# Attention penalty of a four-layer graph network: TensorE turns only the missing edges, VectorE masks out the diagonal and multiplies

## The chip, the core and the metric

The kernel runs on one core of a Trainium2 chip. Five engines work side by side and meet at semaphores: TensorE (PE: matmuls and turns, its weight loads shown apart as PEld), VectorE (DVE), ScalarE (ACT), GpSimd (POOL) and SyncE (SP, which here issues DMAs). The metric is the device time of one execution in microseconds (us); lower is better.

## The reference, cut to what matters

Thirty-two graphs of 256 nodes with 128 features go through four layers one after the other: multi-head attention with a feed-forward part, a graph attention layer (gat1), a layer with four edge relations (rel), and another graph attention layer (gat3). The change touches only the mask of the first one:

```python
x, adj = ...                                   # (32, 256, 128) float32, (32, 256, 256) int32, 0 or 1
eye = jnp.eye(N, dtype=bool)[None]
allowed = (adj > 0) | (jnp.swapaxes(adj, 1, 2) > 0) | eye
scores = jnp.einsum('bhqd,bhkd->bhqk', q * scale, k)
scores = jnp.where(allowed[:, None], scores, -jnp.inf)
attn = jax.nn.softmax(scores, axis=-1)
```

A pair of nodes may attend if there is an edge in either direction, or if it is the diagonal. Where it may not, the kernel adds a penalty of -2^53 to the score.

## The kernel before

A graph's 256 nodes are T = 2 tiles of P = 128 rows, so an adjacency matrix is a tile of 128 partitions x 2 x 256 elements. The 32 graphs form a hand-written software pipeline: `beginning`, then an `iteration` that runs for t = 7 to 30, 24 times, and `ending`. Each engine has its own fixed list of steps, in which `at(n)` is the graph that is n places behind; the order on an engine is that of its list, and semaphores do the rest. In one iteration the steps on one engine therefore belong to up to nine graphs.

The steps round the change, in the order in which one graph meets them:

- `keep_adj` (POOL, L505) turns the integers of a graph into `adj_b`, bf16, in a ring of eight places.
- `edges` (DVE, L1466): one `tensor_scalar` makes `edge_b`, 1 where there is an edge, bf16, in a ring of two. Before it writes a place again it waits for `filled["adj_both"]`, that is, for the matmuls that read the place two graphs ago.
- `adj_both` (PE, L2179 to L2183): per row tile t it adds into one PSUM bank the edges themselves (identity as weights, 256 columns moving), the edges of the other direction (two blocks of 128 x 128 as weights, the identity moving, which turns them) and the identity once more for the diagonal. That is four matmuls for a t and eight for a graph, of 2 x (256 + 128 + 128 + 128) moving columns.
- `penalty0` (DVE, L1475): `pen0` = -2^53 where the sum in PSUM is 0, bf16, in a ring of four. It empties the bank.
- `max_chunk` (DVE, L1501) adds `pen0` to the scores and takes row maxima; `turned_chunk` (PE, L2244) adds it to the turned scores.

In the profile's names `pen0` is shown as `pen`, and all PSUM banks as `small`. Other steps that the text names: `adj_turned` (PE, L2343) turns a block of `adj_b`, `relations_back` (DVE, L1595) copies it out and frees the bank, and `probs("gat1")` (PE, L2112, `pr_gat`) writes the same bank next; `hidden` (ACT, L906) and `ffn_out` (PE, L2306) belong to the feed-forward part; `penalty` (DVE, L1569) and `masked_max` (DVE, L1582) to the graph attention layers, `rest_of_qk` (DVE, L1487) to the first one; L488 and L527 on POOL are a reciprocal root over 128 x 2 numbers and a sum over 128 x 256.

## Time and profile before

| What | us |
|---|---|
| median of 3 runs (865.51 to 866.31) | 865.57 |
| the profiled execution, its own time | 866.3 |
| its span in the trace | 864.5 |
| PE busy | 799.8 (93%) |
| ACT busy | 727.1 (84%) |
| DVE busy | 706.6 (82%) |
| POOL busy | 498.7 (58%) |

The span is what lies between the first and the last instruction; 1.8 us lie around it. The page cuts the span into 40 slices: PE stands at 9 tenths or more from the fifth slice to the 36th, DVE mostly at 8 or 9, and ACT at 9. The chain that ended last, followed back from the last instruction, is 84% PE, 5% DVE, 4% ACT. In the last 164 us (700 to 864) PE is busy for 127.4 us only, since the layers of the last graphs wait for each other. TensorE's granted clock is 1.00 in every stretch of 100 us up to 700, and 0.88 in the mean after it.

### The profile page before, as it was taken

What the parts mean: (1) busy time and instruction counts of PE and PEld (TensorE: products, weight loads), DVE (VectorE), ACT (ScalarE), POOL (GpSimd) and SP (SyncE); (2) the same over time, 40 slices, a digit from 0 to 9 for tenths busy, and PEclk for the clock granted to TensorE, in tenths of its full rate; (3) what the DMA queues carried; (4) which work ended last, traced back from release to release, by engine and by line L of the source; (5) the groups of instructions that cost most, each with busy time, mean ns of one, the idle gap of its engine ahead of it and who ended that gap; (6) DMA issues with size and microseconds to landing.
All of it is one profiled execution on the core that took longest, in us unless ns stands there. A gap on an engine that the chain in (4) does not pass through costs nothing.

```text
span 864.5 us, 23875 instructions
## 1 busy us (share of the span) xinstructions
PE 799.8 (93%) x6424; PEld 653.1 (76%) x6424; DVE 706.6 (82%) x3125; ACT 727.1 (84%) x1857; POOL 498.7 (58%) x1129
## 2 busy tenths in 40 slices
PE   3689999999999999999999999999999999998653
PEld 2456788888888888888888888888888888776442
DVE  3676888889989999888989899988889998856532
ACT  1157799999999999999999999999999999998642
POOL 3345666666666676666666666766666664445311
PEclk9999999999999999999999999999999999999785
DMA  4532332332333222232333322222323213000000
GB/s 104 147 100 77 75 65 71 63 81 82 80 82 74 63 76 68 65 78 65 81 81 81 82 64 77 73 69 64 78 67 93 69 57 75 2 8 8 7 7 12
DMA packets 91923, 57.66 MB, mean 67 GB/s; under 512 B 10896, under 2 KB 87696, under 8 KB 91792
## 3 DMA queue, kind: packets, MB, share of 16 engines
q1 hardware_dynamic: 90016, 55.29, 25.4%
q8 instruction: 54, 0.88, 0.5%
q10 hardware_dynamic: 1776, 0.85, 0.4%
q14 instruction: 77, 0.63, 0.3%
HBM read 39.07 MB, written 16.78 MB: 65 GB/s over the span
## 4 chain that ended last, share of the span: by engine, by line
PE 84%; DVE 5%; issue 5%; ACT 4%; POOL 1%; DMA 1%; SPq 0%; POOLq 0%; DVEq 0%; ACTq 0%
PE small L2112 13%; PE small L2387 10%; PE small L2306 7%; PE o_ps L2261 6%; PE small L2294 6%; PE small L2362 6%; PE s_ps L2216 6%; PE st_ps L2246 6%; PE st_ps L2244 6%; PE small L2193 4%; PE small L2320 3%; PE small L2363 3%; PE small L2203 2%; PE small L2283 2%; PE small L2179 1%
## 5 line engine op out<-in xcount | busy, mean ns | idle before, releaser
L1501 DVE CUSTOM_DVE_ANT_0 masked<-s_ps,pen 128x256 bf16<-128x256 f32 x512 | 191.3, 417 | 9.0 <-PE s_ps L2216 8.9
L863 ACT ACTIVATE pT<-st_ps 128x512 f32<-128x512 f32 x256 | 151.7, 613 | 18.7 <-PE st_ps L2246 18.5
L1617 DVE COPY_PREDICATED u_rel<-rel_is,small 128x512 f32<-128x512 uint16 x128 | 94.0, 735 | 21.1 <-PE small L2363 17.6
L2216 PE MATMUL s_ps<-ks,qs 96*128 96x256 bf16 x512 | 98.6, 278 | 1.1 <-DVE mx L1501 1.0
L2246 PE MATMUL st_ps<-qs,ks 98*128 98x256 bf16 x512 | 98.7, 273 | 0.0
L2244 PE MATMUL st_ps<-pen,identb 128*128 128x512 bf16 x256 | 97.8, 382 | 0.0
L2362 PE MATMUL small<-hT_rel,hTa 128*128 128x256 f32 x256 | 80.4, 396 | 1.0 <-ACT vals_gat L916 0.5
L2246 PEld LDWEIGHTS st_ps<-qs,ks 98*128 98x128 bf16 x512 | 50.6, 99 | 33.7 <-issue 0.8
L2387 PE MATMUL small<-vals_gat,prT_gat 128*128 128x129 f32 x512 | 72.7, 285 | 1.6 <-ACT prT_gat L975 1.6
L603 POOL TENSOR_TENSOR x<-u_elu,x 128x256 f32<-128x256 f32 x32 | 23.3, 728 | 82.4 <-DVE u_elu L1667 82.4
L2387 PEld LDWEIGHTS small<-vals_gat,prT_gat 128*128 128x128 f32 x512 | 63.2, 194 | 9.4 <-ACT prT_gat L975 8.6
L941 ACT ACTIVATE hTa<-hT_rel,rel_c 128x256 f32<-128x256 f32 x128 | 68.6, 543 | 0.1
L2294 PE MATMUL small<-x1T,w1T 128*128 128x256 f32 x256 | 67.7, 390 | 0.6 <-ACT u_gat L929 0.5
L964 ACT ACTIVATE pr_gat<-e_gat,nm_gat 128x256 f32<-128x256 f32 x128 | 61.7, 565 | 3.6 <-DVE nm_gat L1582 3.5
L2306 PE MATMUL small<-w2T,hid 128*128 128x128 f32 x512 | 64.5, 279 | 0.1
L2306 PEld LDWEIGHTS small<-w2T,hid 128*128 128x128 f32 x512 | 59.6, 192 | 4.4 <-ACT hid L906 3.9
L2261 PE MATMUL o_ps<-pT,v_aug 128*32 128x256 f32 x1024 | 61.9, 382 | 0.2 <-ACT pT L863 0.2
L2216 PEld LDWEIGHTS s_ps<-ks,qs 96*128 96x128 bf16 x512 | 49.7, 99 | 13.5 <-DVE mx L1501 4.6
L929 ACT ACTIVATE u_gat<-small,vals_gat 128x256 f32<-128x256 f32 x128 | 56.1, 512 | 4.0 <-PE small L2112 2.0
L815 ACT ACTIVATE y_ln<-r,shift_ln,rstd_ln 128x128 f32<-128x128 f32 x128 | 57.9, 517 | 1.9 <-POOL shift_ln L492 1.6
L815 ACT ACTIVATE y_gat<-x,shift_gat,rstd_gat 128x128 f32<-128x128 f32 x128 | 57.1, 509 | 2.2 <-POOL shift_gat L492 2.1
L906 ACT ACTIVATE hid<-small,b_c 128x256 f32<-128x256 f32 x128 | 55.4, 502 | 1.9 <-PE small L2294 1.7
(167 smaller groups left out, 2357.6 us busy)
## 6 DMA issues: line engine op xcount, KB each, us to landing
scratch_dram<-parts SPq DMA_DIRECT2D x32, 384.0 KB, 2.3
qs<-scratch_dram SPq DMA_DIRECT2D x192, 64.0 KB, 2.9
ks<-scratch_dram SPq DMA_DIRECT2D x192, 64.0 KB, 3.0
adj_i<-in_adj_dram SPq DMA_DIRECT2D x32, 256.0 KB, 3.4
x<-in_x_dram SPq DMA_DIRECT2D x32, 128.0 KB, 3.2
out_dram<-x SPq DMA_DIRECT2D x32, 128.0 KB, 1.9
hid<-in_L_gnn_W_dram ACTq DMA_DIRECT2D x2, 256.0 KB, 6.4
qs<-mT SPq DMA_DIRECT2D x32, 8.0 KB
```

The source lines that it names most:

```text
L815: act.activation(dst[:, t], src[:, t], ACT.Identity if name in ("ln1", "ln2") else ACT.Relu, scale=rstd_t[name][:, v, t:t + 1], bias=shift ...
L863: act.activation(pT[:, n % R_PT], st_ps[:, s % 2], ACT.Exp, scale=QK_SCALE).then_inc(exp_done, 1)
L1501: ins = dve.tensor_tensor_reduce(masked[:, t, i], s_ps[:, t, i], pen0[:, g.place(R_PEN0), t], -1.0, -LOWEST, ALU.add, ALU.min, mx[:, g.pla ...
L2112: return pe.transpose(dst, src, ident[:])
L2216: ins = pe.matmul(s_ps[:, t, i], qs[0:MROW, vs, h0 + i, t * P:(t + 1) * P], ks[0:MROW, vs, h0 + i, :], start=True, stop=True, skip_group_c ...
L2244: pe.matmul(st_ps[:, s % 2], identb[:], mask, start=True, stop=False, skip_group_check=True)
L2246: ins = pe.matmul(st_ps[:, s % 2, i], ks[0:KROWS, vs, h0 + i, t * P:(t + 1) * P], qs[0:KROWS, vs, h0 + i, :], start=False, stop=True, skip ...
L2261: ins = pe.matmul(o_ps[32 * j:32 * j + 32, half], v_aug[:, g.place(R_V), t, 4 * half + j], pT[:, n % R_PT, j % 2], start=(t == 0), stop=(t ...
L2294: ins = pe.matmul(bank(use)[:, i * N:(i + 1) * N], w1T[:, 2 * b + i], x1T[:, g.place(2)], start=True, stop=True)
L2306: ins = pe.matmul(bank("ffn_out")[:, t * P:(t + 1) * P], hid[:, g.place(R_HID), f, t * P:(t + 1) * P], w2T[:, f], start=(f == 0), stop=(f ...
L2362: pe.matmul(bank(use)[:, 0:N], hTa[:, r, 0:P], h, start=True, stop=True)
L2387: ins = pe.matmul(bank(use)[:, t * N:t * N + 1 + D], prT_t[name][:, g.place(R_PRT), c, t * P:(t + 1) * P], v, start=(c == 0), stop=(c == T ...
```

## The change

The complement is computed in place of the edges. A mask `apart` of 8-bit integers, 1 off the diagonal and 0 on it, is built once by DVE at the start of its list (a memset and two `tensor_scalar`, behind a wait for POOL's identity). `edges` becomes a `scalar_tensor_tensor` that writes `none_b` = (adj <= 0) x `apart`, which reads two tensors from SBUF. `adj_both` only turns `none_b`: four matmuls of 128 columns, each complete by itself. `penalty0` becomes a `scalar_tensor_tensor` over the turned bank in PSUM and `none_b` in SBUF: -2^53 where both directions are missing. As `none_b` is now read by `penalty0` too, `edges` waits for `emptied["adj_both"]`, which DVE itself signals, in place of `filled["adj_both"]`.

```diff
+        none_b = sb("none_b", [P, 2, T, N], BF16)
+        apart = sb("apart", [P, T, N], U8)
...
+            dve.memset(apart[:], 1.0).then_inc(apart_ready, 1)
+            dve.wait_ge(apart_ready, 1)
+            dve.wait_ge(ident_ready, 2)
+            for t in range(T):
+                dve.tensor_scalar(apart[:, t, t * P:(t + 1) * P], identb[:], 0.0, None, ALU.is_equal)\
+                    .then_inc(apart_ready, 1)
...
                 if g.has(2):
-                    dve.wait_ge(filled["adj_both"], g.past(2))
-                dve.tensor_scalar(edge_b[:, g.place(2)], adj_b[:, g.place(R_ADJ)], 0.0, None, ALU.is_gt)\
-                    .then_inc(edges_done, 1)
+                    dve.wait_ge(emptied["adj_both"], g.past(2))
+                else:
+                    dve.wait_ge(apart_ready, 1 + T)
+                dve.scalar_tensor_tensor(none_b[:, g.place(2)], adj_b[:, g.place(R_ADJ)], 0.0, apart[:],
+                                         ALU.is_le, ALU.mult).then_inc(edges_done, 1)
...
-                dve.tensor_scalar(pen0[:, g.place(R_PEN0)], bank("adj_both")[:, :].rearrange("p (t n) -> p t n", t=T),
-                                  0.0, MASKED, ALU.is_equal, ALU.mult).then_inc(emptied["adj_both"], 1)
+                dve.scalar_tensor_tensor(pen0[:, g.place(R_PEN0)],
+                                         bank("adj_both")[:, :].rearrange("p (t n) -> p t n", t=T), MASKED,
+                                         none_b[:, g.place(2)], ALU.mult, ALU.mult)\
+                    .then_inc(emptied["adj_both"], 1)
...
                 for t in range(T):
-                    o = bank("adj_both")[:, t * N:(t + 1) * N]
-                    pe.matmul(o, identb[:], e[:, t], start=(t == 0), stop=False, skip_group_check=True)
                     for c in range(T):
-                        pe.matmul(o[:, c * P:(c + 1) * P], e[:, c, t * P:(t + 1) * P], identb[:],
-                                  start=False, stop=False, skip_group_check=True)
-                    ins = pe.matmul(o[:, t * P:(t + 1) * P], identb[:], identb[:],
-                                    start=False, stop=True, skip_group_check=True)
+                        o = bank("adj_both")[:, t * N + c * P:t * N + (c + 1) * P]
+                        ins = pe.matmul(o, e[:, c, t * P:(t + 1) * P], identb[:], start=True, stop=True)
```

No step moves in any list; the line numbers grow by 9 to 15. Two places show it. On PE, in the iteration, between the weighted values (`o_ps`) and the turned scores (`st_ps`), before:

```order
L2387 MATMUL small<-y_rel,prT_rel 128x129 x4
L2261 MATMUL o_ps<-pT,v_aug 32x256 x16
L2179 MATMUL small<-edge_b,identb 128x256
L2181 MATMUL small<-identb,edge_b 128x128 x2
L2183 MATMUL small<-identb 128x128
L2179 MATMUL small<-edge_b,identb 128x256
L2181 MATMUL small<-identb,edge_b 128x128 x2
L2183 MATMUL small<-identb 128x128
L2244 MATMUL st_ps<-pen,identb 128x512
L2246 MATMUL st_ps<-qs,ks 128x256 x2
```

and with the change:

```order
L2398 MATMUL small<-y_rel,prT_rel 128x129 x4
L2272 MATMUL o_ps<-pT,v_aug 32x256 x16
L2195 MATMUL small<-identb,none_b 128x128 x4
L2255 MATMUL st_ps<-pen,identb 128x512
L2257 MATMUL st_ps<-qs,ks 128x256 x2
```

Eight matmuls have become four, with the same neighbours. On DVE, at the first graphs, where `edges` and `penalty0` follow each other closely, before:

```order
L1466 TENSOR_SCALAR edge_b<-adj_b 128x512 x2
L1487 SCALAR_TENSOR_TENSOR rest<-small,bqkv_c,parts 128x256 x2
L1475 TENSOR_SCALAR pen<-small 128x512
L1466 TENSOR_SCALAR edge_b<-adj_b 128x512
L1475 TENSOR_SCALAR pen<-small 128x512
```

and with the change:

```order
L1478 SCALAR_TENSOR_TENSOR none_b<-adj_b,apart 128x512 x2
L1502 SCALAR_TENSOR_TENSOR rest<-small,bqkv_c,parts 128x256 x2
L1488 SCALAR_TENSOR_TENSOR pen<-small,none_b 128x512
L1478 SCALAR_TENSOR_TENSOR none_b<-adj_b,apart 128x512
L1488 SCALAR_TENSOR_TENSOR pen<-small,none_b 128x512
```

Each step stays where it was and is another kind of instruction with one more tensor to read.

## Rows read from the trace of the kernel before

**Rows 1.** The page, part 1: busy us of each engine, share, instructions.

```profile
PE 799.8 (93%) x6424; PEld 653.1 (76%) x6424; DVE 706.6 (82%) x3125; ACT 727.1 (84%) x1857; POOL 498.7 (58%) x1129
```

**Rows 2.** Busy us by stretch: from:to, length, PE, PEld, DVE, ACT, POOL, clock, DMA.

```profile
350.00:450.00 100.00, 100.00 (x850) 83.74 (x853) 89.82 (x407) 94.25 (x243) 65.17 (x148) 1.00 0.30 75
```

**Rows 3.** Timeline of PE in one iteration: start us, us, instruction, [idle before <-releaser].

```profile
451.33 0.28 PE L2179 MATMUL small<-edge_b,identb 128*128 128x256 bf16 x1
451.45 0.28 PE L2181 MATMUL small<-identb,edge_b 128*128 128x128 bf16 x2
451.56 0.22 PE L2183 MATMUL small<-identb 128*128 128x128 bf16 x1
...
451.90 0.38 PE L2244 MATMUL st_ps<-pen,identb 128*128 128x512 bf16 x1
```

**Rows 4.** Groups by form on DVE: xcount, busy us, mean ns of one, idle us before.

```profile
L1501 DVE CUSTOM_DVE_ANT_0 masked<-s_ps,pen 128x256 bf16<-128x256 f32 x512 | 191.3, 417 | 9.0 <-PE s_ps L2216 8.9
L1582 DVE CUSTOM_DVE_ANT_0 e_gat<-u_gat,pen 128x256 f32<-128x256 f32 x128 | 49.0, 419 | 8.6 <-ACT u_gat L929 8.5
...
L1487 DVE SCALAR_TENSOR_TENSOR rest<-small,bqkv_c,parts 128x256 f32<-128x256 f32 x64 | 28.0, 480 | 11.5 <-ACT parts L843 9.3
L1475 DVE TENSOR_SCALAR pen<-small 128x512 bf16<-128x512 f32 x32 | 22.1, 690 | 4.0 <-PE small L2183 3.8 <-issue 0.2
...
L1466 DVE TENSOR_SCALAR edge_b<-adj_b 128x512 bf16<-128x512 bf16 x32 | 9.2, 290 | 0.0
```

**Rows 5.** The same iteration later: edges, then the bank that `adj_turned` used.

```profile
464.70 0.29 DVE L1466 TENSOR_SCALAR edge_b<-adj_b 128x512 bf16<-128x512 bf16 x1
464.80 0.76 POOL L488 TENSOR_TENSOR rstd_front<-vareps_front,minus_half 128x2 f32<-128x2 f32 x1
...
467.01 0.22 DVE L1595 COPY adj_b<-small 128x128 bf16<-128x128 bf16 x1 [0.36 <-PE small L2343]
...
467.29 0.42 PEld L2112 LDWEIGHTS small<-ident,pr_gat 128*128 128x128 f32 x4 [0.16 <-DVE adj_b L1595]
...
467.86 0.52 PEld L2306 LDWEIGHTS small<-w2T,hid 128*128 128x128 f32 x4 [0.15 <-ACT hid L906]
```

**Rows 6.** Waits over the whole span: waiter <- releaser, us in total, times, longest.

```profile
DVE adj_b L1595 <- PE small L2343: 12.2, 25, 2.0
```

**Rows 7.** Timeline of DVE behind the penalty of the same iteration.

```profile
453.41 0.42 DVE L1501 CUSTOM_DVE_ANT_0 masked<-s_ps,pen 128x256 bf16<-128x256 f32 x1 [0.23 <-PE s_ps L2216]
```

**Rows 8.** Timeline of the first microseconds, DVE and POOL.

```profile
3.99 0.25 DVE L1457 BATCH_NORM_AGGREGATE moments_front<-stats_front 128x2 f32<-128x6 f32 x2
...
9.01 0.19 POOL L483 TENSOR_SCALAR vareps_front<-moments_front 128x2 f32<-128x2 f32 x1
```

**Rows 9.** Timeline of the start, PE and DVE at the first three graphs.

```profile
33.48 0.42 PE L2181 MATMUL small<-identb,edge_b 128*128 128x128 bf16 x2
33.70 0.31 PE L2183 MATMUL small<-identb 128*128 128x128 bf16 x1
34.05 0.69 DVE L1475 TENSOR_SCALAR pen<-small 128x512 bf16<-128x512 f32 x1 [1.09 <-PE small L2183]
...
36.08 0.69 DVE L1475 TENSOR_SCALAR pen<-small 128x512 bf16<-128x512 f32 x1 [1.19 <-PE small L2183]
```

**Rows 10.** The chain that ended last, 683 to 701: start us, us, what.

```profile
687.88 0.28 DVE edge_b L1466
688.17 0.94 DVE rel_is L1604 x2
```

**Rows 11.** Timeline of POOL and DVE in the first iteration, where they overlap.

```profile
84.57 0.69 POOL L488 TENSOR_TENSOR rstd_front<-vareps_front,minus_half 128x2 f32<-128x2 f32 x1
...
84.80 0.42 DVE L1582 CUSTOM_DVE_ANT_0 e_gat<-u_gat,pen 128x256 f32<-128x256 f32 x1 [0.74 <-ACT u_gat L929]
...
85.59 0.79 POOL L527 TENSOR_TENSOR h0b<-y_front,bo_all 128x256 f32<-128x256 f32 x1
85.70 0.82 DVE L1569 TENSOR_SCALAR pen<-adj_b 128x512 bf16<-128x512 bf16 x1
```

More of the change, by code:

```diff
@@ L11 @@
 U16 = mybir.dt.uint16
+U8 = mybir.dt.uint8
 AX_X = mybir.AxisListType.X
@@ L146, in gnn_kernel @@
         PEN_RING = {1: 1, 3: R_PEN}
-        edge_b = sb("edge_b", [P, 2, T, N], BF16)
+        none_b = sb("none_b", [P, 2, T, N], BF16)
+        apart = sb("apart", [P, T, N], U8)
         pen0 = sb("pen0", [P, R_PEN0, T, N], BF16)
@@ L206, in gnn_kernel @@
         ident_ready = sem("ident_ready")
+        apart_ready = sem("apart_ready")
         halves_ready = sem("halves_ready")
@@ L2175, in adj_both @@
                 pe.wait_ge(edges_done, g.done())
-                e = edge_b[:, g.place(2)]
+                e = none_b[:, g.place(2)]
                 for t in range(T):
-                    o = bank("adj_both")[:, t * N:(t + 1) * N]
-                    pe.matmul(o, identb[:], e[:, t], start=(t == 0), stop=False, skip_group_check=True)
                     for c in range(T):
-                        pe.matmul(o[:, c * P:(c + 1) * P], e[:, c, t * P:(t + 1) * P], identb[:],
-                                  start=False, stop=False, skip_group_check=True)
-                    ins = pe.matmul(o[:, t * P:(t + 1) * P], identb[:], identb[:],
-                                    start=False, stop=True, skip_group_check=True)
+                        o = bank("adj_both")[:, t * N + c * P:t * N + (c + 1) * P]
+                        ins = pe.matmul(o, e[:, c, t * P:(t + 1) * P], identb[:], start=True, stop=True)
                 ins.then_inc(filled["adj_both"], 1)
```

## The prediction
> **What bounds the kernel now.** I read the shares of the engines first, then the stretch in the middle, then the timeline of one iteration, since a mean over stages says little. TensorE is busy for 93% of the span [rows 1] and for all of the 100 us from 350 to 450, at a granted clock of 1.00; ScalarE is busy for 94% of that stretch and VectorE for 90% [rows 2]. So TensorE sets the pace there, but the two others have only 6 and 10 us in 100 to spare: a microsecond taken from TensorE counts only while neither becomes late. The change takes from TensorE and gives to VectorE, so the question is where VectorE's added time lies and who waits behind it.
>
> **What TensorE loses.** In the iteration the eight matmuls of `adj_both` take from 451.33 to 451.90, when the next step starts: 0.57 us. The first, of 256 columns, is 0.12 ahead of the next, and two of 128 columns take 0.11, so one takes 0.055 [rows 3]. Four of 128 columns then take 4 x 0.055 = 0.22, and 0.01 for the first: 0.23. The saving is 0.34 at most; I take 0.33 us for a graph. Weights are changed with each of the small ones today already, at that distance, so no new cost of loading is in sight.
>
> **What VectorE gains in work.** The edges take 0.29 us today, and the penalty 0.69 for the same 512 elements out of PSUM [rows 4]. The trace has no `scalar_tensor_tensor` of two SBUF tensors, so I bound it. With 256 elements, an instruction that reads PSUM and SBUF takes 0.417 us and one that reads two SBUF tensors 0.419: where the second tensor lies costs nothing. The lower end is then the penalty's 0.69 for 512 elements, the upper one twice the 0.419, 0.84 [rows 4]. The mean of `rest`, 0.48 for 256 elements, is the nearest of its kind and a little dearer, but it reads a scalar of each partition, which the new ones don't. I take 0.69 for the new edges, so +0.40 us for a graph (+0.55 at the upper end), and for the new penalty 0.69 to 0.84, so 0 to +0.15, of which I take 0. A gain on VectorE is out, since the cheapest row of 512 elements that is cheaper reads one 16-bit tensor alone.
>
> The Trainium skill ("VectorE: DVE Perf Modes", What auto-detection actually checks) says that an instruction of two sources goes at twice the rate only if every tensor is of 16 bits. `apart` has 8. By that rule the new edges run at the plain rate, which is what I took from the rows; with a 16-bit `apart` the rule would allow about half of it, and by what follows the sum would be the same, as the wait ahead of L1595 hides the rest.
>
> **Does the 0.40 reach the end?** In the iteration VectorE has work without a visible pause from the edges at 464.70 to L1595 at 467.01, where it has waited 0.36 us for TensorE's L2343 [rows 5]. That wait occurs 25 times for 12.2 us in all [rows 6]; 22 of these lie in settled iterations, the others in the ending. L1595 frees a bank, and TensorE's weight loads for `pr_gat` have waited 0.16 us for it: here VectorE being late is TensorE being late at once. But just behind it the loads of L2306 wait 0.15 us for ScalarE's `hid` [rows 5], which doesn't hang on that bank; some 0.10 of delay would vanish there. So the slack is 0.36 + 0.10 = 0.46 us against 0.40 of added work: no slip, with 0.06 to spare. At the upper end, 0.55, the slip is 0.09.
>
> The new penalty has its own cover. Behind it `max_chunk` waits 0.23 us for TensorE's scores [rows 7]. TensorE now comes 0.33 earlier and VectorE doesn't, so VectorE is 0.1 late there by the reading at its start, less what the instruction needs anyway; TensorE asks for that result a whole chunk later. I put 0.01 of slip for an iteration here. ScalarE follows TensorE from the turned scores on and moves with it. The net for a settled iteration is -0.32 us.
>
> The new wait in `edges` is for VectorE's own penalty of two graphs ago, which is ahead of it in its own list by nearly an iteration; it holds nothing but at the third graph, where it is one instruction away. What it takes off, the wait for TensorE's matmuls, held nothing in the iteration either.
>
> **The mask's building** adds three instructions of at most 512 elements to VectorE's start, 3 x 0.69 = 2.1 us at the very most [rows 4]. POOL takes up the moments, finished at 4.24, only at 9.01 [rows 8]: hidden by 4.8 us. Without that cover it would cost up to 2.1, once.
>
> **The start.** Here small matmuls stand at 0.11 (33.48 to 33.70 for two), twice the distance of the iteration, and penalty and matmuls of the first three graphs take turns: VectorE idles 1.09 and 1.19 us for the bank [rows 9]. Four in place of eight save 0.6 each time, 1.2 together, and the edges of the third graph (+0.4) go beside the matmuls of the second. The edges of the fourth and fifth graph, amid chunks that TensorE waits for, give back some 0.6. Between -1.2 and 0, I take -0.6. The fourth and fifth graph save 0.3 together on TensorE, as part of it falls into waits. In the first two iterations L1595 has no wait ahead of it, so the 0.40 comes through against the 0.33: +0.1 for both.
>
> **The ending.** Around 688 the chain that ended last runs through VectorE, the edges at 687.88 among it [rows 10], and those of the last graph 2 us behind: +0.8. TensorE's saving counts for one of three graphs, -0.3: +0.5.
>
> **Sum.** 22 x -0.32 = -7.0; start -0.6; two more graphs -0.3; first iterations +0.1; ending +0.5: -7.3 us. The profiled execution's 866.3 (span 864.5 and 1.8 around it) would become 859.0. It was 0.7 above the median of the three runs, so against the median of 865.57 I forecast 858.3 us.
>
> **Rivals.** *VectorE or ScalarE takes back part of it.* Both are near their limit [rows 2], and if the new instructions are at their upper ends, or ties after the penalty cost 0.1 to 0.2 in place of 0.01, a settled iteration gives 0.1 to 0.24: 22 of them 2.2 to 5.3, with the other terms (-0.3) 860.0 to 863.1, say 862. For it speaks that a spare of 0.06 is thin; against it that the wait ahead of L1595 is there in every settled iteration.
>
> *The edges are held by POOL.* At 85.70 VectorE's L1569, 0.29 us elsewhere, took 0.82: it started 0.11 behind POOL's L527 and ended with it [rows 11]. In the iteration POOL's L488, 0.76 us long, runs at 464.80, across the edges [rows 5]. Were they held for its length, they would cost 0.40 + 0.7 = 1.1, 0.64 above the slack, and an iteration would be 0.31 longer: 22 x 0.31 = 6.8, and with the other terms (about +0.5, as the first two iterations and the ending pay it too) 873 us. It decides from 0.79 us of added work on (0.46 + 0.33). Against it: L1582, which reads two SBUF tensors, started at 84.80 inside L488 and took its usual 0.42 [rows 11]. So only POOL's wide instructions hold, and none lies there in the iteration.
>
> The Trainium skill ("SBUF — State Buffer", Who interferes with whom) says that a VectorE instruction with two SBUF inputs contends with a GpSimd one that reads SBUF, and that the one issued second is blocked until the first has finished. Taken by its word L488 would hold the edges whenever it starts first, which is this rival; the trace agrees for L527 and not for L488.
>
> *The chip doesn't see it.* The saving is hidden and the added work too: within 0.2%, 864 to 867. For that TensorE's lead would have to be lost at each iteration on ScalarE, and at 94% it is idle for 5.7 us in 100 [rows 2].
>
> **How the numbers follow.** Forecast 70% (855.3 to 861), partial gain 15% (861 to 863.8), no change 6%, held edges 9% (over 867.3). The low end is the full saving on 29 graphs, 9.6, and the start's 1.2, less 0.5 in the ending: 10.3 us. The range of 855.3 to 864.0 takes in that and the partial gain, and leaves out the last two cases. A measurement of this kernel can tell some 0.2% (1.7 us) from no change. Faster by more than that: 70 + 15 = 85%; same 6%; slower 9%.
>
> **What the profile after would show.** Four matmuls in 0.23 us; new edges of 0.69 us and a penalty of 0.69; the wait of 0.36 ahead of the copy out (L1595 now) gone or nearly, and TensorE's wait for it still about 0.16; an iteration 0.32 shorter; VectorE busy some 12 us more in all. It would be wrong if the edges show over 0.85 us, if they stretch where POOL runs, or if TensorE's wait for that bank has grown by more than 0.1.

## The result and the profile after

| What | before | after |
|---|---|---|
| median, us | 867.52 (7 runs, 865.51 to 867.79) | 863.39 (7 runs, 862.67 to 863.90) |
| ratio, 95% interval | | 0.9962 (0.9953 to 0.9972) |
| the profiled execution, span | 866.3, 864.5 | 863.64, 861.8 |
| a settled iteration in it | 23.78 | 23.46 |

By the ratio of the runs the change is faster by 0.38% (0.28 to 0.47%), more than the 0.2% that can be told from nothing, and less than half of the 0.84% that was forecast; the two medians alone are 4.1 us or 0.48% apart. The 858.3 was 5.1 us too low; the range of 855.3 to 864.0 held the time. Of the 5.1, 2.0 lie in the kernel before, whose median was 865.57 over the three runs on which the forecast stood and is 867.52 over all seven; 3.1 are gain that did not come. Against the profiled execution of before the loss is plainer: 866.3 less 7.3 should have been 859.0 and was 863.64, 2.7 us down in place of 7.3.

The page, part 1 (answers to [rows 1]), and the windows (as in [rows 2]: from:to, length, PE, PEld, DVE, ACT, POOL, clock, DMA):

```profile
PE 789.6 (92%) x6296; PEld 642.9 (75%) x6296; DVE 717.2 (83%) x3128; ACT 727.3 (84%) x1857; POOL 509.8 (59%) x1129
```

```profile
350.00:450.00 100.00, 100.00 (x850) 83.50 (x853) 91.83 (x411) 94.92 (x245) 67.33 (x149) 1.00 0.33 77
```

TensorE has 10.2 us less to do and VectorE 10.6 more; ScalarE has nothing new. POOL, which the diff does not touch, is busy for 11.1 us more. That line is the first sign of what the prediction had not seen: POOL is held by VectorE.

The timeline of PE (answers to [rows 3]) and the groups by form on DVE (to [rows 4]: xcount, busy us, mean ns, idle before):

```profile
450.75 0.40 PE L2195 MATMUL small<-identb,none_b 128*128 128x128 bf16 x4
450.99 0.38 PE L2255 MATMUL st_ps<-pen,identb 128*128 128x512 bf16 x1
```

```profile
L1478 DVE SCALAR_TENSOR_TENSOR none_b<-adj_b,apart 128x512 bf16<-128x512 bf16 x32 | 21.8, 685 | 0.1
L1488 DVE SCALAR_TENSOR_TENSOR pen<-small,none_b 128x512 bf16<-128x512 f32 x32 | 21.3, 665 | 1.5 <-PE small L2195 1.3 <-issue 0.2
```

The four matmuls last 450.99 - 450.75 = 0.24 us, where 0.23 was said. The edges take 0.685 us (0.69 was said) and the penalty 0.665 (0.69).

The iteration (to [rows 5]; lines are 9 to 15 higher, so L1610 is L1595 of before, L2127 is L2112, L2317 is L2306, L491 is L488) and the waits (to [rows 6]):

```profile
463.79 0.69 DVE L1478 SCALAR_TENSOR_TENSOR none_b<-adj_b,apart 128x512 bf16<-128x512 bf16 x1
463.88 1.16 POOL L491 TENSOR_TENSOR rstd_front<-vareps_front,minus_half 128x2 f32<-128x2 f32 x1
...
466.10 0.22 DVE L1610 COPY adj_b<-small 128x128 bf16<-128x128 bf16 x1
...
466.38 0.42 PEld L2127 LDWEIGHTS small<-ident,pr_gat 128*128 128x128 f32 x4 [0.16 <-DVE adj_b L1610]
466.95 0.74 PEld L2317 LDWEIGHTS small<-w2T,hid 128*128 128x128 f32 x6 [0.16 <-ACT hid L909]
```

```profile
DVE adj_b L1610 <- PE small L2354: 4.3, 3, 2.0
```

The 22 waits of 0.36 us ahead of the copy are gone and only the three of the ending are left; TensorE still waits 0.16 for the bank and 0.16 for `hid`. The slack took in VectorE's 0.40 just as computed. The new number is POOL's: `rstd_front` takes 1.16 us, 0.76 before [rows 5]. It starts 0.09 us behind the edges, and what the edges are longer, 0.40, it is longer too. So VectorE and POOL do meet here, and POOL is the one held.

The edges' starts give the iterations. In this execution 21 iterations, from the edges at 134.48 to those at 628.05, take 493.57 us; before, from 131.73 to 631.18, 499.45. That is 5.9 us gained. The changed kernel then reached the first of them 2.75 us later than before, and that ate half of it. Timeline of the start and windows of the same stretch:

```profile
85.85 0.48 DVE L1457 BATCH_NORM_STATS2 stats_front<-x 128x6 f32<-128x128 f32 x2 [2.32 <-DMA x<-in_x_dram]
...
89.65 0.66 PE L2127 MATMUL small<-ident,pr_gat 128*128 128x128 f32 x4 [1.87 <-DVE adj_b L1610]
```

```profile
86.00:90.00 4.00, 2.06 (x12) 1.19 (x11) 3.96 (x20) 2.47 (x6) 3.08 (x6) 1.00 0.62 135
90.00:95.00 5.00, 5.00 (x32) 4.79 (x31) 2.70 (x9) 2.33 (x5) 1.50 (x5) 0.66 0.33 57
```

VectorE waits 2.32 us for the load of a graph, TensorE then for VectorE, and behind the pause (2.06 us busy in 4) the granted clock falls: 0.66 in the mean of the next 5 us, between its levels of 1.2 and 2.4 GHz.

### The profile page after: what moved, and what is told of

It is laid out like the page before. It is cut to its first block and busy times, and to the rows that moved or that the text cites. A ratio compares the mean times of both kernels' runs of the same rounds, so it can differ in the third digit from the quotient of the medians.

```text
span 861.8 us, 23625 instructions
## 1 busy us (share of the span) xinstructions
PE 789.6 (92%) x6296; PEld 642.9 (75%) x6296; DVE 717.2 (83%) x3128; ACT 727.3 (84%) x1857; POOL 509.8 (59%) x1129
## 5 line engine op out<-in xcount | busy, mean ns | idle before, releaser
L2317 PE MATMUL small<-w2T,hid 128*128 128x128 f32 x512 | 65.7, 282 | 0.0
L2317 PEld LDWEIGHTS small<-w2T,hid 128*128 128x128 f32 x512 | 60.7, 194 | 4.2 <-ACT hid L909 3.5
```

The costliest lines, as they stand in the source:

```text
L2317: ins = pe.matmul(bank("ffn_out")[:, t * P:(t + 1) * P], hid[:, g.place(R_HID), f, t * P:(t + 1) * P], w2T[:, f], start=(f == 0), stop=(f ...
```

## The experiments

All ratios are to the kernel before, run on the same chip; its medians there were 866.3 to 867.0, and 867.5 for the result.

| kernel | median, us | ratio (95%) | iteration (median of 18), us | long `shift_ln` of 18 | long `shift_rel` of 18 |
|---|---|---|---|---|---|
| before (first 3 runs, its profile) | 865.57 | | 23.783 | 2 | 2 |
| changed (profile of the result) | 863.39 | 0.9962 (0.9953 to 0.9972) | 23.454 | 2 | 3 |
| again | 862.39 | 0.9949 (0.9938 to 0.9961) | 23.546 | 14 | 15 |
| after_x | 863.02 | 0.9962 (0.9951 to 0.9974) | 23.535 | 11 | 12 |
| before_x | 867.21 | 1.0005 (0.9997 to 1.0014) | 23.801 | 13 | 12 |
| after_neg | 861.37 | 0.9941 (0.9929 to 0.9953) | 23.587 | 9 | 9 |
| after_pad | 863.11 | 0.9957 (0.9945 to 0.9970) | 23.520 | 0 | 18 |
| before_pad | 866.93 | 1.0004 (0.9996 to 1.0013) | 23.783 | 0 | 18 |
| after_act | 860.66 | 0.9939 (0.9926 to 0.9953) | 23.455 | 3 | 4 |
| before_act | 866.16 | 0.9996 (0.9988 to 1.0005) | 23.784 | 0 | 0 |
| after_16 | 862.89 | 0.9964 (0.9950 to 0.9977) | 23.462 | 0 | 1 |
| start_neg | 860.96 | 0.9938 (0.9923 to 0.9953) | 23.471 | 0 | 0 |
| mixed | 860.74 | 0.9935 (0.9922 to 0.9948) | 23.538 | 0 | 18 |
| mixed_plain | 860.09 | 0.9927 (0.9915 to 0.9940) | 23.458 | 0 | 1 |
| after_pad2 | 860.91 | 0.9931 (0.9917 to 0.9944) | 23.472 | 0 | 0 |
| mixed_pad2 | 860.05 | 0.9918 (0.9903 to 0.9933) | 23.458 | 0 | 0 |

An iteration is the distance of two edges between 200 and 632 us. "Long" counts POOL instructions of over 0.28 us that otherwise take 0.195; the two columns are explained below.

### Is the late load the cause?

`again` has no edit. `after_x` and `before_x` move one line of SP's `beginning`:

```diff
-                store_parts(at(4))
                 load_x(at(5))
+                store_parts(at(4))
```

> The changed kernel once more, without an edit. Theory: the graph input x of the first iteration lands late because its load is queued behind the store of the parts, so VectorE waits about 2.3 us for it at 85.8 us in every execution, and the time is 863.4 us again. Rival: that wait and the fall of TensorE's granted clock to 0.5 at 90.6 to 94.1 us were chance in the one execution that was profiled; then this profile shows neither, and its own time is about 861.

> The changed kernel, with the load of x of the sixth graph issued ahead of the store of the parts of the fifth instead of behind it, 0.5 us or more earlier and with nothing in front of it. Theory (the late load took back the gain of the start): the wait of 2.3 us ahead of the front statistics at 85.8 is gone, and the time falls by 1.5 to 2.5 us against the changed kernel, to 861 to 862. Rival (the load only covered something else that is late, ScalarE's scores of gat1 or the maxima): the wait is gone and the time stays within 0.5 us of 863.4.

> The kernel before with the same one move of the load of x. Theory: in its profile x landed 0.02 us ahead of its use, so nothing waits for it and the move brings 0 to 0.3 us. Rival: its executions fall into two groups, at 865.5 to 866.3 and at 867.5 to 867.8, because the load is late in some of them; then the move brings all of them to about 865.5, a gain of about 2 us.

The rival of the first held: in the profile of `again` nothing waits for x and the clock does not fall. Yet its own time was 862.56, not 861. The load took 2.5 us from issue to landing there, as in most profiles (2.1 to 2.7), and 5.0 in the result's; among the later ones only that of `start_neg` had it again, with 5.2, and that execution was its slowest by 3 us (864.07, the others 859.5 to 861.1). Moving the load brought neither kernel anything. So the late load is an accident of some executions, and it explains the profile of the result but not its median. By the shift of the same VectorE instructions against the profile of before, the result's profile fell back by 2.5 us from 80 to 134 us, and that of `again` by 0.2. `start_neg` fell back by 1.2 there; the other 2.6 us of its slow execution went between 780 and 800 us, where its granted clock was 0.66 from 780 to 790.

What `again` showed in its place is that the iteration is 23.54 us long in most cases there, and 23.46 in the rest. Both lengths stand in the profiles of `again`, `after_x` and the result. Laid side by side, a long one and a short one part on POOL. First the short one, in the result's profile (timelines of POOL, DVE, ACT and PEld put together in order of time):

```profile
518.59 0.19 POOL L495 TENSOR_TENSOR shift_ln<-neg_mean_ln,rstd_ln 128x2 f32<-128x2 f32 x1
518.65 0.48 DVE L1619 TENSOR_SCALAR rel_is<-adj_b 128x512 uint16<-128x512 bf16 x2
...
520.25 0.20 POOL L495 TENSOR_TENSOR shift_rel<-neg_mean_rel,rstd_rel 128x2 f32<-128x2 f32 x1
520.29 0.30 DVE L1584 TENSOR_SCALAR pen<-adj_b 128x512 bf16<-128x512 bf16 x1
520.48 0.88 ACT L818 ACTIVATE y_rel<-x,shift_rel,rstd_rel 128x128 f32<-128x128 f32 x2 [0.78 <-POOL shift_rel L495]
...
521.99 0.60 ACT L866 ACTIVATE pT<-st_ps 128x512 f32<-128x512 f32 x1
...
523.33 0.20 POOL L495 TENSOR_TENSOR shift_gat<-neg_mean_gat,rstd_gat 128x2 f32<-128x2 f32 x1
523.62 0.88 ACT L818 ACTIVATE y_gat<-x,shift_gat,rstd_gat 128x128 f32<-128x128 f32 x2
525.62 0.52 PEld L2294 LDWEIGHTS small<-woT,ctxT 128*128 128x128 f32 x4
```

and the long one, in that of `again`:

```profile
516.36 0.36 POOL L495 TENSOR_TENSOR shift_ln<-neg_mean_ln,rstd_ln 128x2 f32<-128x2 f32 x1
516.41 0.47 DVE L1619 TENSOR_SCALAR rel_is<-adj_b 128x512 uint16<-128x512 bf16 x2
...
518.05 0.28 DVE L1584 TENSOR_SCALAR pen<-adj_b 128x512 bf16<-128x512 bf16 x1
518.07 0.32 POOL L495 TENSOR_TENSOR shift_rel<-neg_mean_rel,rstd_rel 128x2 f32<-128x2 f32 x1
518.43 0.88 ACT L818 ACTIVATE y_rel<-x,shift_rel,rstd_rel 128x128 f32<-128x128 f32 x2 [0.79 <-POOL shift_rel L495]
...
519.75 0.60 ACT L866 ACTIVATE pT<-st_ps 128x512 f32<-128x512 f32 x1
...
521.24 0.20 POOL L495 TENSOR_TENSOR shift_gat<-neg_mean_gat,rstd_gat 128x2 f32<-128x2 f32 x1
521.47 0.88 ACT L818 ACTIVATE y_gat<-x,shift_gat,rstd_gat 128x128 f32<-128x128 f32 x2
523.46 0.52 PEld L2294 LDWEIGHTS small<-woT,ctxT 128*128 128x128 f32 x4
```

POOL's `shift_ln` starts 0.06 us ahead of VectorE's `rel_is` in the one and 0.05 in the other, and takes 0.19 or 0.36. Seen at the trace's nanoseconds, over all profiles a lead of 55 ns and more gave 0.195, one of 50 and less gave 0.36, and from 51 to 54 both occur. For `shift_rel` and the penalty behind it the leads part elsewhere: 32 to 84 ns ahead gave 0.195 (0.04 us in the short iteration above), from 6 ns ahead to 24 behind gave 0.31 to 0.35, and none lies between. POOL works its list off in order, so `shift_gat` comes later, too. In the short iteration it ends at 523.53, 0.09 ahead of `y_gat`; in the long one at 521.44, and `y_gat` starts 0.03 behind. In 71 of the 72 iterations with such a collision in the profiles that have the change's edges in the loop this distance is 34 to 36 ns, and it is never less: it waited. The weights of `woT` follow `y_gat` by 2.00 and 1.99 us: TensorE comes as much later as ScalarE does. ScalarE's `y_rel`, which waits for `shift_rel` itself, is no second way for the delay: counted from `rel_is` it comes at 1.83 and 2.02, but `pT` behind it at 3.34 in both, and `y_gat` at 4.97 and 5.06. The spans of POOL in a profile are rough, but the wait of `y_gat` and the length of the iteration, on other engines, show the hold as well. In the kernel before there is room at this place (POOL and ACT timelines):

```profile
524.89 0.20 POOL L492 TENSOR_TENSOR shift_gat<-neg_mean_gat,rstd_gat 128x2 f32<-128x2 f32 x1
525.51 0.88 ACT L815 ACTIVATE y_gat<-x,shift_gat,rstd_gat 128x128 f32<-128x128 f32 x2
```

525.51 - 525.09 = 0.42 us. TensorE and ScalarE come 0.33 earlier now, POOL's chain does not, so 0.09 are left, and a hold of 0.17 no longer fits. `before_x` shows the other side: with 13 long `shift_ln` its iteration is 23.80 for 23.78.

### Taking the collisions away

A filler on VectorE, a reciprocal of one number per partition, moves `rel_is` away from `shift_ln`. It adds work to the engine whose work had been put in doubt. Nothing reads what it writes.

```diff
                 moments("rel", at(7))
+                dve.reciprocal(pad[:, 1:2], pad[:, 0:1])
                 relation(at(7), 0)
```

> The changed kernel with one tiny instruction more in VectorE's iteration: a reciprocal of one number per partition, about 0.06 us, between the moments of the rel layer and rel_is (L1619). It computes nothing that is used. In the runs so far POOL's shift_ln took 0.195 us when it started 52 ns or more ahead of rel_is, and 0.36 when it started 46 to 51 ns ahead; iterations of the second kind are 23.54 us long in the changed kernel and those of the first kind 23.46. Theory (POOL and VectorE collide there, ScalarE has no slack left to cover it): with the filler the lead is over 0.1 us, shift_ln takes 0.195 in all iterations, they are 23.46 long, and the time falls by 1.2 to 2 us, to 860.7 to 861.7, though VectorE does more. Rival (VectorE's load as such makes the 0.1): the iteration stays at 23.54 or grows, and the time is 862.5 to 864.

> The kernel before with the same filler. Theory: the collision is gone here too, but ScalarE waits 0.45 us for the turned scores in each iteration and covered it, so the iteration stays at 23.78 to 23.80 us and the time within 0.7 us of the kernel before. Rival (the collision costs the kernel before as much as the changed one): the iteration falls to 23.70 and the time by 2 us.

In the changed kernel the collision at `shift_ln` went (0 of 18), and the iteration stayed at 23.52 all the same; the time did not fall. By its text the theory had missed. The trace says why (timelines of POOL and DVE):

```profile
516.30 0.19 POOL L496 TENSOR_TENSOR shift_ln<-neg_mean_ln,rstd_ln 128x2 f32<-128x2 f32 x1
...
517.99 0.34 POOL L496 TENSOR_TENSOR shift_rel<-neg_mean_rel,rstd_rel 128x2 f32<-128x2 f32 x1
517.99 0.29 DVE L1586 TENSOR_SCALAR pen<-adj_b 128x512 bf16<-128x512 bf16 x1
```

`shift_rel` now meets the penalty of gat1, 4 ns apart, in 18 of 18. `before_pad` has the same 18 of 18 and stays at 23.783, so there the collision costs nothing. To tell the collision from VectorE's load, a second filler parts the second pair:

```diff
                 relation(at(7), 2)
+                dve.reciprocal(pad[:, 2:3], pad[:, 0:1])
                 penalty(1, at(6))
```

> The changed kernel with two fillers on VectorE, 0.06 us each in its list: one ahead of rel_is (L1619), as in the first filler kernel, and one between the third rel_is and the penalty of gat1 (L1584). With one filler POOL's shift_rel, 4 ns behind L1584, took 0.34 us in place of 0.20. Theory (what lengthens the iteration is POOL, held by VectorE in these two places; its list runs in order to shift_gat, which ScalarE's y_gat needs and for which only 0.08 us are left of the 0.42 of the kernel before): with both fillers shift_ln and shift_rel take 0.20 in every iteration, shift_gat is ready 0.08 us ahead of y_gat, the iteration is 23.45 to 23.48 throughout, and the time is 861.3 to 862.4. Rival (VectorE's added work itself makes it): the iteration is 23.55 or more, more than with one filler, and the time over 863.

```profile
516.11 0.20 POOL L496 TENSOR_TENSOR shift_ln<-neg_mean_ln,rstd_ln 128x2 f32<-128x2 f32 x1
...
517.80 0.20 POOL L496 TENSOR_TENSOR shift_rel<-neg_mean_rel,rstd_rel 128x2 f32<-128x2 f32 x1
517.87 0.27 DVE L1586 TENSOR_SCALAR pen<-adj_b 128x512 bf16<-128x512 bf16 x1
```

Both POOL instructions take 0.20 in every iteration, and the iteration is 23.472 (nearly all from 23.46 to 23.48), with more work on VectorE than with one filler. So 0.05 of the 0.07 us of `after_pad` come from POOL being held, and not from VectorE's load. One part was not as expected: `shift_gat` ends only 0.03 to 0.04 us ahead of `y_gat`, not 0.08, so the fillers take up room too, and 0.02 us of the iteration stay. The median of 860.91 is below the 861.3 to 862.4 that were expected and below the 862.39 of `again`; since the two intervals of the ratio overlap by a little, the time alone would not prove it, and the traces do.

### Is ScalarE the new bound?

Another reading of the 0.09 was that ScalarE had used up its slack. A tiny activation tests it:

```diff
                 copy_o(at(5))
+                act.activation(pad[:], b1_c[:, 0:1], ACT.Identity)
                 exps(at(4), 0)
```

> The changed kernel with one tiny instruction more in ScalarE's iteration, an activation of one number per partition behind o_sb and ahead of the exps of the turned scores, about 0.2 us of ScalarE; nothing uses what it writes. There ScalarE waited 0.45 us for TensorE in each iteration of the kernel before, and 0 to 0.14 in the changed one. Theory (the changed kernel has used up ScalarE's slack, so ScalarE now sets a part of the pace): the iteration grows by 0.06 to 0.2 us, from 23.46 to 23.54 to 23.6 to 23.7, and the time by 1.5 to 4 us against the changed kernel's 862.4 to 863.4. Rival (TensorE alone sets the pace, as in the kernel before): the iteration and the time stay.

> The kernel before with the same tiny activation on ScalarE. Theory: its 0.45 us of slack ahead of the turned scores covers 0.2, the iteration stays at 23.78 to 23.80 us and the time within 0.7 us of the kernel before. Rival: it grows by 0.1 or more here too, 2 us or more in all.

The theory fell for the changed kernel: the iteration stayed at 23.455. In time order, the `pT` row of before, and the filler with its `pT` in the changed kernel (timelines of ACT):

```profile
523.88 0.60 ACT L863 ACTIVATE pT<-st_ps 128x512 f32<-128x512 f32 x1 [0.47 <-PE st_ps L2246]
```

```profile
519.25 0.19 ACT L1373 ACTIVATE pad<-b_c 128x1 f32<-128x1 f32 x1
519.49 0.60 ACT L867 ACTIVATE pT<-st_ps 128x512 f32<-128x512 f32 x1
```

0.47 us of waiting have become 0.14 with the change (in the result's profile `o_sb` ends at 521.85 and `pT` starts at 521.99), and the filler fits in: it starts inside the tail of `o_sb`, and 0.05 are still idle behind it (519.44 to 519.49). ScalarE's own load is near its limit but not over it; it was late in the long iterations because it waited for POOL. The median of 860.66 is no gain of the filler that could be shown, as its interval overlaps with that of `again`. `before_act` stayed at 23.784 and at 866.16, as expected.

### The edges in another way

`after_neg` leaves VectorE's edges at one source and puts the diagonal on TensorE: a tile `less` of -1 on the diagonal is added to the two turned diagonal blocks, so the product is 0 there.

```diff
-                dve.scalar_tensor_tensor(none_b[:, g.place(2)], adj_b[:, g.place(R_ADJ)], 0.0, apart[:],
-                                         ALU.is_le, ALU.mult).then_inc(edges_done, 1)
+                dve.tensor_scalar(none_b[:, g.place(2)], adj_b[:, g.place(R_ADJ)], 0.0, None, ALU.is_le)\
+                    .then_inc(edges_done, 1)
...
-                        ins = pe.matmul(o, e[:, c, t * P:(t + 1) * P], identb[:], start=True, stop=True)
+                        pe.matmul(o, e[:, c, t * P:(t + 1) * P], identb[:], start=(t == 0 and c == 0),
+                                  stop=False, skip_group_check=True)
+                        if c == t:
+                            ins = pe.matmul(o, identb[:], less[:], start=False, stop=True, skip_group_check=True)
```

> The same mask in another way: VectorE's edges stay one instruction of one source (no edge where adj <= 0, 0.29 us), and the diagonal is left out by two more matmuls of 128 columns that add the negative identity to the turned blocks; the penalty is the product as in the change. TensorE then needs six matmuls, 0.34 us, for a graph. Theory (VectorE's added 0.40 us is hidden in the iteration): an iteration is 0.11 us longer than the changed kernel's 23.455, at 23.56, which is 2.4 us over 22 iterations, less 0.8 to 1.5 us of VectorE's work in the beginning and the ending: 864 to 865. Rival (the 0.40 us on VectorE costs something in each iteration): an iteration is no longer than 23.46, and the time is at or below 863.

```profile
L1472 DVE TENSOR_SCALAR none_b<-adj_b 128x512 bf16<-128x512 bf16 x32 | 9.1, 288 | 0.1
```

The iteration is 23.587, near the 23.56 that was expected, but the time is 861.37, over 2 us lower than expected. Two things were missed: in two of three profiles (`again`, `after_x`) the changed kernel itself runs mostly at 23.54, so against them the six matmuls lose 0.05 and not 0.11; and beginning and ending gain more. Its nine collisions cost nothing: its iteration saves 0.20, so 0.42 - 0.20 = 0.22 us should be left ahead of `y_gat`. Its trace has 0.20 in a free iteration and 0.06 in one with a collision, and both kinds last 23.587. Timeline of DVE in `again`, where the change spends what it had won at the bank (0.55 here for 1.19 of [rows 9]):

```profile
35.32 0.69 DVE L1488 SCALAR_TENSOR_TENSOR pen<-small,none_b 128x512 bf16<-128x512 f32 x1 [0.55 <-PE small L2195]
...
49.77 0.69 DVE L1478 SCALAR_TENSOR_TENSOR none_b<-adj_b,apart 128x512 bf16<-128x512 bf16 x1
51.06 0.69 DVE L1478 SCALAR_TENSOR_TENSOR none_b<-adj_b,apart 128x512 bf16<-128x512 bf16 x1
```

From the start of the penalties to 45 us `again` moves ahead by 1.27 against before (+0.51 at 32 us, -0.76 at 42). The edges of the fourth and fifth graph, amid the chunks, give 0.35 and 0.40 back, and at the first iterations the rest of it goes too: +0.2 at 100 us, -0.04 at 134.

`start_neg` takes the six matmuls for the first five graphs alone (`g.k < 5`). The other three take them for the first five and the last three: `mixed_plain` without a filler, `mixed` with one and `mixed_pad2` with two:

```diff
+            def plain(g):
+                return g.k < 5 or g.k > 28
...
+                if plain(g):
+                    dve.tensor_scalar(none_b[:, g.place(2)], adj_b[:, g.place(R_ADJ)], 0.0, None, ALU.is_le)\
+                        .then_inc(edges_done, 1)
+                    return
```

> The changed kernel with the six-matmul edges for the first five graphs alone, and no filler. Theory: the beginning gains 0.9 us against the changed kernel at the first iteration, the iterations stay at 23.46 to 23.55 and the ending still gives back 1.3 us: 862.4 less 0.9, 861.3 to 862.3. Rival (the loss of the beginning comes from the loads and not from the edges): 862.4 to 863.4 as the changed kernel.

> The edges in the way that is cheaper for each stage: one source and six matmuls (with the negative identity) for the first five graphs and the last three, and the change's two sources and four matmuls for the 24 between; with the filler ahead of rel_is. Theory (the change's added VectorE work costs 1.0 us in the beginning and 1.3 us in the ending, and its iteration is 23.46 without the collision): the six-matmul kernel's 861.4 less 22 times 0.12 is 858.7, so 858.2 to 859.7, faster than all kernels so far. Rival (what is saved in the iteration is lost when the pipeline drains, whatever the edges are there): 860.5 to 862.

> The mixed kernel without the filler: one source and six matmuls for the first five and the last three graphs, the change's edges between. Theory: the filler only moved the collision of POOL and VectorE from shift_ln to shift_rel (0.34 us there in each iteration), and without it some executions run at 23.46 to 23.47 us an iteration; the time is 859.5 to 860.7, at or below the mixed kernel's 860.74. Rival: the filler helped, and the time is over 861.

> The mixed kernel (one source and six matmuls for the first five and the last three graphs) with the same two fillers. Theory: iterations of 23.46 in all executions, so 859 to 860, and at or below 860.09, the kernel without fillers. Rival: fillers cost what they bring, 860.5 to 861.5.

`start_neg` went to 860.96, 1.4 below `again`, a little more than the 0.9 that was expected. The two intervals overlap, so that is a sign and no proof. Its profile has no collision, and iterations of 23.471 for 23.546 alone are 1.8 us in 24; how much of the 1.4 comes from the start is not shown by it. The table of stages further down gives the six matmuls 0.4 us there in the mean, with ranges that overlap. `mixed` missed its 858.2 to 859.7 with 860.74: its one filler made the 18 collisions, and its iteration is 23.538. Without a filler it is 23.458 and 860.09, with both 23.458 and 860.05. These two are the fastest kernels of the study; their intervals (0.9915 to 0.9940 and 0.9903 to 0.9933) lie below that of the result (0.9953 to 0.9972), and the second also below that of `again` (0.9938 to 0.9961), which the first just touches. They are not told apart from each other.

The ending is where the change's VectorE work meets wide POOL instructions. DVE and POOL timelines of `again`:

```profile
741.43 0.72 POOL L558 TENSOR_TENSOR x1g<-y_ln,ln1g_b 128x256 f32<-128x256 f32 x1 [1.58 <-ACT y_ln L818]
741.45 0.99 DVE L1597 CUSTOM_DVE_ANT_0 e_gat<-u_gat,pen 128x256 f32<-128x256 f32 x1
```

and of before:

```profile
745.76 0.41 DVE L1582 CUSTOM_DVE_ANT_0 e_gat<-u_gat,pen 128x256 f32<-128x256 f32 x1
...
746.09 0.73 POOL L555 TENSOR_TENSOR x1g<-y_ln,ln1g_b 128x256 f32<-128x256 f32 x1 [1.58 <-ACT y_ln L815]
```

VectorE is 0.35 us late there, so POOL is 0.02 ahead of it and not 0.33 behind, and the instruction takes 0.99 for 0.41. Here VectorE is held, by 0.58. The ending of `again` gives back 1.3 us: +0.2 up to 740 us, with the last graphs' edges and TensorE's saving in it, and 1.0 between 741 and 747, which are the 0.35 and the hold. The other four profiles of the change's edges without a filler on VectorE show the same place (`e_gat` of 0.96 to 0.98, 0.9 to 1.05 lost), the two with a filler don't. The ending scatters, though: 0.0 in the execution of `after_act`, and in that of `mixed_pad2` 2.6 us were lost between 778 and 800, where the granted clock fell (windows):

```profile
780.00:790.00 10.00, 8.71 (x41) 7.00 (x41) 5.58 (x19) 7.93 (x21) 2.63 (x7) 0.76 0.01 2
```

`after_16` and `after_pad` lost 1.3 us each at the same place, at a mean clock of 0.83 from 780 to 790; before and `again` have 1.00 there.

### Eight bits or sixteen

```diff
-        apart = sb("apart", [P, T, N], U8)
+        apart = sb("apart", [P, 3 * P], BF16)
...
+                w = bass.AP(w.tensor, w.offset, [list(w.ap[0]), [P, T], [1, N]])
```

> The changed kernel with the mask apart in 16 bits in place of 8 (384 numbers a partition, read as two overlapping rows of 256, since two full rows don't fit in the memory), so that all tensors of the edges have 16 bits. The Trainium skill (VectorE: DVE Perf Modes, What auto-detection actually checks) would have the edges at about half of 0.69 us then. Theory: 0.35 to 0.4 us, the added work in the beginning and the ending mostly gone, and the time 861 to 862. Rival: 0.69 us again, since an instruction of two tensors runs at one rate whatever they hold, and the time stays at 862.4 to 863.4.

```profile
L1480 DVE SCALAR_TENSOR_TENSOR none_b<-adj_b,apart 128x512 bf16<-128x512 bf16 x32 | 21.8, 685 | 0.1
```

The rival held: 685 ns, as with 8 bits, and the time as the changed kernel's. The twofold rate that the expectation took from the Trainium skill ("VectorE: DVE Perf Modes", What auto-detection actually checks) does not come to this instruction; here the measurement decides.

## Why the prediction went wrong, point by point

Three terms of the sum were mis-sized, each by about a microsecond: the start, the iterations and the ending. Why the one in the iterations was, the experiments show; for the other two the traces show it in part.

- **Prices of the instructions.** Right: 0.24 us for four matmuls (0.23 said), edges 0.685 (0.69), penalty 0.665 (0.69). The bound of 0.84 was never reached.
- **The slack ahead of L1595.** Right: the wait of 0.36 is gone, TensorE still waits 0.16, and nothing slips there. Nor does the penalty's tie cost more than its 0.01: an iteration without a collision is 0.33 shorter.
- **"ScalarE follows TensorE from the turned scores on and moves with it."** This is the step that failed in the iteration. ScalarE's `y_gat` also needs POOL's `shift_gat`, which does not move; 0.09 us of 0.42 are left, and POOL loses 0.17 when `rel_is` starts within some 50 ns behind `shift_ln`, or 0.14 when the penalty of gat1 starts together with `shift_rel`. The forecast of -0.32 holds in the iterations without a collision (-0.33), the others give -0.24. The 21 iterations of `again` brought 5.0 us, 6.7 by the forecast; those of the result's profile 5.9. The first rival had named this loss ("0.1 to 0.24" for an iteration, 15%), but with another cause.
- **The start: "-0.6", with -0.3 for two more graphs and +0.1.** Mis-sized. The gain at the bank is 1.27 (1.2 said), and the edges of the fourth and fifth graph take back 0.75 (0.6 said), but the rest is given back as well before the pipeline has settled: +0.4 in the mean of the table below, where -0.8 was forecast. Of these 1.2 us, 0.6 are given back in this way, some 0.15 of them as dearer edges; for the rest of them no cause is shown. The other 0.6 lie in the kernel before, as shown below the table.
- **The ending: "+0.5".** Mis-sized. Up to 740 us it was as forecast (+0.2 with the 22nd iteration, +0.15 in the mean of seven profiles): the last two edges cost 0.8 in `again`. What the sum left out is the 0.9 to 1.05 between 741 and 747, with the held `e_gat` of 0.58 in it, in five of the seven. The +1.1 in the mean also has 0.4 from the fallen clock of `after_16` and `after_pad`, which the change need not have caused.
- **Edges held by POOL (9%).** Refuted as a price: the edges took 0.71 at the most in all profiles, also at the one or two places in each where POOL's reciprocal root (L488 of before, L491) had started 0.25 us or more ahead of them. (The row it rested on, L1569, ended 0.14 behind L527 and not with it.) What it missed is the other direction: the edges hold POOL, 1.16 for 0.76 us. That hold costs nothing, since POOL waits for VectorE's `u_elu` behind it: that wait falls from 41.2 to 34.1 us over the 18 iterations from 200 to 620 us and takes up the 0.40 each time.
- **The chip doesn't see it (6%).** Refuted, the interval ends at 0.9972.

The stages of all profiles but that of `start_neg`, which mixes late load and fallen clock, each worked out as the shift of one and the same VectorE instruction (at 32, 134 and 629 us) against the profile of before, and the ending from the spans, means in us:

| profiles | 32 to 134 | 134 to 629 | ending |
|---|---|---|---|
| before, before_x, before_pad, before_act | -0.6 (-1.6 to +0.4) | +0.2 (0.0 to +0.4) | -0.1 (-0.4 to +0.3) |
| the change's edges throughout, with or without fillers, 7 profiles | -0.2 (-0.6 to +0.5) | -5.7 (-6.6 to -5.0) | +1.1 (0.0 to +2.2) |
| six matmuls in beginning and ending: after_neg, mixed, mixed_plain, mixed_pad2 | -0.6 (-1.1 to -0.1) | | +0.1 (-0.7 to +1.6) |

The result's profile, with the late load, is left out of the first column. The profile of before, on which the prediction stood, was itself 0.6 slower up to 134 us than the mean of its like. The traces show why. Timeline of DVE in `before_pad`, the bank of the second and third graph (to [rows 9]):

```profile
33.60 0.69 DVE L1477 TENSOR_SCALAR pen<-small 128x512 bf16<-128x512 f32 x1 [0.57 <-PE small L2186]
35.11 0.69 DVE L1477 TENSOR_SCALAR pen<-small 128x512 bf16<-128x512 f32 x1 [0.67 <-PE small L2186]
```

In `before_pad` and `before_act` the eight matmuls of these graphs take 0.51 us from the first to the last, in before and `before_x` 0.93, at the same mean granted clock of 0.99 to 1.00 from 32 to 34 us. So two of four profiles wait for the bank 1.04 us less without any change. The changed kernels' four matmuls take 0.29 there in all profiles, and 0.17 one graph later, so they never had the higher rate at this place. Against before and `before_x` the change brings -0.4 at the start, against the other two +1.2. That the forecast built on 0.11 us for a small matmul there was right for its one profile, but not for every execution. The difference of the first two lines is +0.4, -5.9 and +1.2, together -4.3, where the medians say -4.1 (result) and -4.6 (`again`). Up to 32 us the changed kernels are 0.2 later in the mean, less than the profiles of one kernel differ there (0.5), so that a price of building the mask is neither shown nor excluded. The forecast was -0.8, -6.7 (21 iterations) and, with the 22nd, +0.2. So 1.2 us of the missing gain went at the start, 0.8 in the iterations and 1.0 in the ending. With so few profiles these three are estimates: by the scatter of their means they are good to about 0.5, 0.2 and 0.3. The profiled execution of the result came to -2.7 by another way, since the late load and the clock behind it cost it some 2.5.

What stays open: what sets the rate of TensorE's small matmuls near 33 us, where the rest of the start's gain goes, why the granted clock falls near 785 us in some executions, why some executions have their load land 2.5 us later, and what puts a whole execution into the phase with or without collisions. No run controlled any of these.

## What to carry to other kernels

When the engine that bounds a loop is made faster, list for every engine that follows it what else it waits for, and by how much that is ahead: the chain that doesn't move (here POOL's, 0.42 us ahead) is the real slack, not only the wait next to the edit. Here 0.40 us of added VectorE work was free in the full loop, where a wait of 0.36 took it up, and cost something where the pipeline fills and drains, so the two can use different forms of one step, as `mixed_plain` does. And where two engines' short instructions start within some tens of nanoseconds of each other, compare whole iterations of several profiles before trusting the mean of one.

## What the runs showed of the hardware that was not expected

- A POOL instruction on 128 x 2 numbers (`shift_ln`) took 0.195 us with a lead of 55 ns and more over a one-source 16-bit VectorE instruction (`rel_is`, 512 elements), and 0.36 with one of 46 to 50, so having started first did not protect it. The Trainium skill ("SBUF — State Buffer", Who interferes with whom) gives the shared ports to whoever issues first, for its whole instruction. The start times here agree with that only from a lead of 55 ns on. `shift_rel`, ahead of the penalty of gat1, was safe with 32 ns and more, so the lead that protects is not one number even here.
- The two-source edges held POOL's `rstd_front` for their own added length. In `again` that is 1.16 for 0.76 us in each settled iteration; the means below are over all 32 graphs. Groups by form on POOL, of before and of `again`:

```profile
L488 POOL TENSOR_TENSOR rstd_front<-vareps_front,minus_half 128x2 f32<-128x2 f32 x32 | 23.9, 747 | 0.0
```

```profile
L491 POOL TENSOR_TENSOR rstd_front<-vareps_front,minus_half 128x2 f32<-128x2 f32 x32 | 32.8, 1024 | 0.0
```

- A filler of 0.13 us that takes 0.05 to 0.07 of the list made iterations shorter or not, depending only on whom it moved out of whose way.
- A `scalar_tensor_tensor` over 512 elements takes 0.685 us with a second tensor of 8 or of 16 bits.
